# Weighting and adding the expert rows of every second tile on GpSimd instead of VectorE

## The chip, the cores and the metric

The kernel is one program on one core of a Trainium2 chip. The time is device microseconds for one execution. Engines are called by the short names of the profile: PE is TensorE (PEld its weight loads), DVE is VectorE, ACT is ScalarE, POOL is GpSimd, SP is SyncE.

## What is computed

Two transformer layers over 16 x 256 = 4096 tokens of width 128. The first layer adds to x a windowed attention and a mixture of 16 experts, of which each token takes four (`TOP` = 4), weighted by a softmax. The second adds a causal windowed attention and a feed-forward in quantized FP4. The part that the change touches is the end of the first layer and the start of the second:

```python
sel = jnp.take_along_axis(exp_out, topi[..., None], axis=2)   # four expert rows a token
fused = jnp.sum(w[..., None] * sel, axis=2)                    # weighted and added
x = x + attention0(xn) + fused
xn = _layernorm(x, axis=-1)
x = x + attention1(xn) + feed_forward1(xn)                     # attention1: 16 heads, window 64, LayerNorm on q and k
```

All is in float32.

## The kernel before

The tokens lie in 32 tiles of 128 (`NT` = 32), the residual in `X[:, x]`, one tile a column of 128 floats in each of 128 partitions. The first layer leaves the experts' outputs, sorted by expert, in the HBM tensor `slot_y`, and for each token of a tile four row numbers (`slot`) and four weights (`topw`). The residual `X` does not have the experts' part yet. It is added in `attention1`, the second attention, tile by tile and well ahead of where a tile is used.

`attention1` is one software pipeline over cycles i = -8 to 33, with no scheduler: each engine runs the same function `cycle(i)` in its own order, and semaphores tie them together. On **DVE**, cycle i does in this order:

- `maximum(i + 1)`: four reduces (L1387) over the scores of tile i + 1 that PE has made in PSUM; `max_high` (L1393)
- `moment(i)`: variances of the q and k heads of tile i + 4 (L1442), and of tile i + 8 `bn_stats` (L1446) and `bn_aggr` (L1448), the mean and variance of the LayerNorm; then a tick on `moments`, for which ScalarE waits before the two activations of `seeds`
- `max_low` (L1397), which gives PE the maxima to transpose (`m_ready`)
- `center(i + 5)` (L1431), `denominators(i - 1)` (L1403), `add(i - 2)` (L1413), `over_sums(i - 1)` (L1408)
- `add_expert(i + 9, k)` for k = 0 to 3: X = rows * weight + X, one scalar_tensor_tensor of 128 elements each (L1421), with the three operations of `deviations(i)` (L1458, L1460, L1463), `scale(i + 4)` (L1467) and `normalize(i + 8)` (L1471, ticks `xn_ready`) between them

So a tile x gets its experts in cycle x - 9, its moments in cycle x - 8, and its normalised row at the end of that cycle.

**PE** in cycle i makes the query scores of tile i + 1 (L1166 and L1173; each bank waits for the exponentials of tile i - 1, which were read from it), the head sums of tile i - 1 (L1211, L1216), the key scores of tile i (L1183, L1187, L1193; they wait for the maxima of tile i + 1, which free the banks), and the transposes and projections (L1233 to L1256). **ACT** first does `seeds(i)` (L1322, L1324), then the exponentials of tile i (L1330), then copies.

**GpSimd** (POOL) has a queue of its own. `gather(b)` issues eight indirect DMAs (L1137) for the pair b of tiles 2b and 2b + 1: four expert rows for each token of each tile, into one of four buffers in the space of `Q`. It waits until the buffer's earlier pair was added (`summed`). `add_row(x)` (L1146) adds a constant output row to `X[:, x]` once the tile has been normalised (`xn_ready`); `add(x)` on DVE needs it in cycle x + 2. The queue reads: gather pairs 1, 2 and 3, then for b = 0 to 15: add_row(2b), add_row(2b + 1), gather(b + 4) while there is one. Pair 0 is gathered at the end of the first layer (L447).

Of the kernel before, what the change touches and what calls it, by code (L numbers as in the profile page):

```python
# [12 lines left out]
P = 128  # L13
# [53 lines left out]
def bc(ap, shape):  # L67

    return ap.to_broadcast(shape)

def build(nc, io, out):
    x_d = io["L0_attn_x"].rearrange("b s d -> (b s) d")
    out_d = out.rearrange("b s d -> (b s) d")
    B, S, D = io["L0_attn_x"].shape
    T = B * S
    NT = T // P
    E, _, F = io["w1T"].shape
    TOP = 4
    NS = T * TOP // P + E
    H = 16  # L80
    HD = D // H

    ctx = ExitStack()
    with ctx:
        def sb(name, shape, dt=FP32):
            return ctx.enter_context(nc.sbuf_tensor(name, shape, dt))

        slot_x = nc.dram_tensor("slot_x", (NS * P, D), FP32, kind="Internal").ap()
        slot_y = nc.dram_tensor("slot_y", (NS * P, D), FP32, kind="Internal").ap()
        X = sb("X", [P, NT, D])  # L90
        XN = sb("XN", [P, NT, D])
        ident = sb("ident", [P, P])
        identb = sb("identb", [P, P], BF16)
        PA = ctx.enter_context(nc.psum_tensor("banks", [P, 8, 512], FP32))
        topw = sb("topw", [P, NT, TOP])
        slot = sb("slot", [P, NT, TOP], I32)
        SEG, ROWS = T // P, T // P + 15
        XT, Q = sb("XT", [P, T + 2 * SEG]), sb("Q", [P, SEG, D])
        K, V = sb("K", [P, ROWS, D]), sb("V", [P, D, ROWS])

        kept = Region(K[:].rearrange("p r d -> p (r d)")[:, 16 * D:])
        const = AttentionConstants(kept)
        I = io["L1_ffn_w_gate"].shape[0]
        wT = kept("wT", [P, 2, I])
        dT = kept("dT", [P, -(-I // P), D])
        IC, G = -(-I // P), 2 * D // HD
        raw1 = (kept("g_in", [P, 2, IC, D]), kept("d_in", [P, I]), kept("wmean", [P, G, 1]), kept("bmean", [P, G, 1]),
                kept("bv", [P, 1]), kept("bv_rep", [P, P]), kept("bout", [P, D]))
        cleared = Region(V[:].rearrange("p d r -> p (d r)")), Region(XT[:])
        V1 = [cleared[p // 3](f"V{p}", [P, 3, 4, 16, HD]) for p in range(5)]  # L110
        q2 = cleared[0]("q2", [P, 2 * (D + I) // 16, 16])
        at_queries = Region(Q[:].rearrange("p q d -> p (q d)"))
        rows1 = [[[at_queries(f"rows{p}{t}{k}", [P, D]) for k in range(TOP)] for t in range(2)] for p in range(4)]
        got1 = [[nc.alloc_semaphore(f"got{p}{t}") for t in range(2)] for p in range(4)]
        layer0(nc, io, x_d, X, XN, ident, identb, PA, topw, slot, slot_x, slot_y, NT, NS, E, F, TOP, (XT, Q, K, V),
               (const, raw1, cleared, V1, rows1, got1))
        attention1(nc, const, X, XN, ident, identb, PA, NT, (slot, topw, slot_y, TOP), (V1, rows1, got1),
                   (wT, dT) + raw1, q2)
        ffn2(nc, wT, dT, X, XN, out_d, ident, PA, NT, q2)
# [53 lines left out]
def layer0(nc, io, x_d, X, XN, ident, identb, PA, topw, slot, slot_x, slot_y, NT, NS, E, F, TOP, held, later):  # L173
# [4 lines left out]
    D, T = P, NT * P  # L178
# [21 lines left out]
    with phase(nc) as new_sem, ExitStack() as c:  # L200
        sb = lambda n, s, d=FP32: c.enter_context(nc.sbuf_tensor("z_" + n, s, d))
        sem = lambda n: new_sem("z_" + n, False)
# [172 lines left out]
        def _(pool):  # L375
# [38 lines left out]
            for t in range(NT):  # L414
                for k in range(TOP):
                    nc.gpsimd.indirect_dma_start(  # L416
                        out=slot_x, out_offset=bass.IndirectOffsetOnAxis(ap=slot[:, t, k:k + 1].bitcast(U32), axis=0),
                        in_=X[:, t], in_offset=None).then_inc(sent[t % 2], 16)
# [26 lines left out]
            for t in range(2):  # L445
                for k in range(TOP):
                    nc.gpsimd.indirect_dma_start(  # L447
                        out=rows1[0][t][k], out_offset=None, in_=slot_y,
                        in_offset=bass.IndirectOffsetOnAxis(ap=slot[:, t, k:k + 1].bitcast(U32), axis=0)
                    ).then_inc(got1[0][t], 16)  # L450

# [611 lines left out]
def attention1(nc, const, X, XN, ident, identb, PA, NT, gathered, begun, raw, q2):  # L1063
# [14 lines left out]
    with phase(nc) as new_sem, ExitStack() as c:  # L1078
# [22 lines left out]
        PT = [sb(f"PT{p}", [P, R, R, P]) for p in range(2)]  # L1101
        rden = [sb(f"rden{p}", [P, P]) for p in range(2)]
        attT = [sb(f"attT{p}", [P, P]) for p in range(2)]
        (clear, summed, xn_ready, xT_kept, row_added, proj_made, cen_ready, sq_ready, qkn_ready, qk_kept,
         v_kept) = (sem(n) for n in ("clear", "summed", "xn_ready", "xT_kept", "row_added", "proj_made", "cen_ready", "sq_ready", "qkn_ready",
                                     "qk_kept", "v_kept"))
        score_made, max_done, m_ready, turned, mT_kept = (sem(n) for n in ("score_made", "max_done", "m_ready", "turned", "mT_kept"))
        key_made, exp_done, pv_made, attT_ready, out_made, added = (
# [5 lines left out]
        projp, vmid = PA[:, 4, 0:3 * D], PA[:, 4, 3 * D:4 * D]  # L1114
        qkTp, xTp, mTp = PA[:, 5, 0:2 * D], PA[:, 5, 2 * D:3 * D], PA[:, 5, 3 * D:3 * D + 64].bitcast(BF16)
        outp, sumsT, denT = PA[:, 6, 0:D], PA[:, 7, 0:P], PA[:, 7, P:2 * P]

        def first_key(x, jj):
            return max(0, QW * (2 * (x % 2) + jj - 1))
# [5 lines left out]
        def wait(eng, sem, n):  # L1125
            if n > 0:
                eng.wait_ge(sem, n)
# [3 lines left out]
        @block.gpsimd  # L1131
        def _(pool):
            def gather(b):
                wait(pool, summed, 2 * (b - 3))
                for t in range(2):
                    for k in range(TOP):
                        nc.gpsimd.indirect_dma_start(  # L1137
                            out=rows[b % 4][t][k][:], out_offset=None, in_=slot_y,
                            in_offset=bass.IndirectOffsetOnAxis(ap=slot[:, 2 * b + t, k:k + 1].bitcast(U32), axis=0)
                        ).then_inc(got[b % 4][t], 16)  # L1140

            def add_row(x):
                pool.wait_ge(xn_ready, x + 1)
                if x == 0:
                    pool.wait_ge(row_kept, 1)
                nc.gpsimd.tensor_tensor(X[:, x], X[:, x], const.out_row[:], ALU.add).then_inc(row_added, 1)  # L1146

            gather(1)
            gather(2)
            gather(3)  # L1150
            for b in range(NB):
                add_row(2 * b)
                add_row(2 * b + 1)
                if b + 4 < NB:
                    gather(b + 4)
# [224 lines left out]
        def _(dve):  # L1380
# [32 lines left out]
                nc.vector.tensor_tensor(X[:, x], X[:, x], outp, ALU.add).then_inc(added, 1)  # L1413

            def add_expert(x, k):
                t, b = x % 2, x // 2
                if k == 0:
                    dve.wait_ge(got[b % 4][t], 16 * TOP * (b // 4 + 1))
                else:
                    tok.wait()  # L1420
                ins = nc.vector.scalar_tensor_tensor(out=X[:, x], in0=rows[b % 4][t][k][:], scalar=topw[:, x, k:k + 1],  # L1421
                                                     in1=X[:, x], op0=ALU.mult, op1=ALU.add)
                if k < TOP - 1:
                    tok.mark(ins)
                else:
                    ins.then_inc(summed, 1)
# [7 lines left out]
            def moment(i, has):  # L1434
# [6 lines left out]
                    dve.wait_ge(sq_ready, i + 5)  # L1441
                    nc.vector.tensor_reduce(mv[:, 2:2 * H + 2], csq[i % 2][:], AX.X, ALU.add).then_inc(var_ready, 1)  # L1442
                if has(i + 8):
                    dve.wait_ge(summed, i + 9)
                    tok.wait()
                    tok.mark(nc.vector.bn_stats(stats[:], X[:, i + 8]))  # L1446
                    tok.wait()
                    tok.mark(nc.vector.bn_aggr(mv[:, 0:2].rearrange("p c o -> p (c o)"), stats[:]))  # L1448
# [362 lines left out]
```

## Time and profile before

| | us |
|---|---|
| median of 3 runs | 876.32 |
| the three runs | 874.64, 876.32, 879.18 |
| the profiled execution's own time | 874.5 |
| its span | 872.8 |
| PE busy | 734.9 (84%) |
| DVE busy | 769.9 (88%) |
| ACT busy | 541.2 (62%) |
| POOL busy | 344.8 (40%) |

The second attention runs from about 407 to 716 us of the span. Times in the rows are microseconds from the span's start. "Idle before" of an engine names what ended the idle time; idle time of an engine that holds nobody up costs nothing. Matmuls are pipelined and their ends are modelled, and spans on POOL are rough.

### The profile page before, as it was taken

How to read it: one execution, taken by the hardware profiler on the slowest of the kernel's cores; microseconds unless marked ns; L12 is line 12 of the kernel's file. 1: busy time of each engine (PE TensorE's matmuls, PEld its weight loads, DVE VectorE, ACT ScalarE, POOL GpSimd, SP SyncE). 2: the span in 40 equal slices, each digit the busy share in tenths (PEclk: the TensorE clock that was granted, in tenths of full speed). 3: DMA queues.
4: the chain of work that ended last, by engine and by line, in shares of the span. 5: the costliest groups of instructions: out<-in, count | busy, mean ns of one | idle time of the engine just before them, and what ended most of it. 6: DMA issues, size and time to landing. Idle time of an engine off the chain costs nothing. (4 is left out here: it accounts for less than half of the span.)

```text
span 872.8 us, 27796 instructions
## 1 busy us (share of the span) xinstructions
PE 734.9 (84%) x9152; PEld 595.8 (68%) x9153; DVE 769.9 (88%) x1370; ACT 541.2 (62%) x1606; POOL 344.8 (40%) x350
## 2 busy tenths in 40 slices
PE   3997889999999969994469999999999967666665
PEld 2876889999999969983236666666666544554545
DVE  6778999999999999995679998999998757999995
ACT  4265777888888848863347768777767634433342
POOL 4038888888887000406777765452000000000000
PEclk9998999999999989997579999999999998999996
DMA  8914687877878776651212211110000000000000
GB/s 297 401 60 131 177 245 207 258 216 222 256 222 249 203 227 191 183 151 39 52 49 51 53 41 39 30 37 18 3 4 3 3 3 6 13 13 18 13 18 19
DMA packets 90557, 96.52 MB, mean 111 GB/s; under 512 B 12659, under 2 KB 63539, under 8 KB 90419
## 3 DMA queue, kind: packets, MB, share of 16 engines
q1 hardware_dynamic: 62354, 41.77, 15.6%
q10 hardware_dynamic: 19872, 36.18, 14.9%
q0 software_dynamic: 8192, 16.79, 6.4%
q8 instruction: 78, 1.28, 0.6%
q14 instruction: 61, 0.49, 0.2%
HBM read 65.34 MB, written 29.36 MB: 109 GB/s over the span
## 5 line engine op out<-in xcount | busy, mean ns | idle before, releaser
L416 POOL DMA_INDIRECT slot_x<-X,slot x128 | 188.2, 1471 | 77.8 <-DVEq L877 39.1
L727 ACT ACTIVATE z_hid<-banks,z_b1T 128x128 f32<-128x128 f32 x576 | 164.5, 374 | 31.9 <-PE banks L584 12.8
L595 PE MATMUL banks<-z_w2T,z_hid 128*128 x1152 | 153.9, 277 | 3.0 <-ACT z_hid L727 2.9
L584 PE MATMUL banks<-z_xT,z_w1s 128*128 128x128 f32 x1152 | 155.3, 279 | 0.0
L595 PEld LDWEIGHTS banks<-z_w2T,z_hid 128*128 128x128 f32 x1152 | 140.5, 192 | 4.8 <-issue 4.3
L584 PEld LDWEIGHTS banks<-z_xT,z_w1s 128*128 128x128 f32 x1152 | 143.4, 196 | 0.0
L1137 POOL DMA_INDIRECT Q<-slot_y,slot x120 | 114.3, 953 | 39.0 <-issue 34.0
L1387 DVE TENSOR_REDUCE a_mx<-banks 128x4 f32<-128x512 f32 x128 | 79.5, 683 | 16.3 <-PE banks L1173 15.5
L1330 ACT ACTIVATE a_PT<-banks 128x512 f32<-128x512 f32 x128 | 66.1, 603 | 20.7 <-PE banks L1193 20.4
L1322 ACT ACTIVATE a_ln<-a_mv,a_eps 128x33 f32<-128x33 f32 x36 | 11.6, 323 | 78.1 <-DVEq L1452 78.1
L1727 PE MATMUL banks<-K,f_xqT 128*128 128x352 f32 x128 | 45.1, 499 | 12.8 <-DVE f_hid L1650 12.2
L1421 DVE SCALAR_TENSOR_TENSOR X<-Q,topw,X 128x128 f32<-128x128 f32 x128 | 45.5, 355 | 11.0 <-DMA Q<-slot_y,slot 8.5
L1344 ACT ACTIVATE a_QT<-banks,K 128x128 f32<-128x128 f32 x128 | 50.4, 531 | 0.0
L572 PE MATMUL banks<-ident,z_xin 128*128 128x128 f32 x144 | 29.0, 284 | 20.2 <-DMA z_xin<-slot_x 15.3
L1146 POOL TENSOR_TENSOR X<-X,K 128x128 f32<-128x128 f32 x32 | 14.9, 478 | 76.5 <-DVE XN L1471 76.3
L1727 PEld LDWEIGHTS banks<-K,f_xqT 128*128 128x128 f32 x128 | 25.1, 207 | 27.7 <-issue 17.3
L735 ACT COPY z_yo<-banks 128x256 f32<-128x256 f32 x72 | 27.1, 376 | 23.2 <-issue 19.7
L1173 PE MATMUL banks<-a_KT,a_QT 32*64 32x128 f32 x2048 | 40.6, 284 | 0.0
L939 DVE TENSOR_TENSOR XN<-Q,K 128x4096 f32<-128x4096 f32 x9 | 39.8, 4421 | 0.0
L945 DVE TENSOR_REDUCE z_S<-XN 128x512 f32<-128x4096 f32 x9 | 39.7, 4414 | 0.1
L1173 PEld LDWEIGHTS banks<-a_KT,a_QT 32*64 32x64 f32 x2048 | 32.5, 133 | 10.1 <-issue 9.9
L1166 PE MATMUL banks<-K,identb 128*128 128x512 bf16 x128 | 36.9, 390 | 1.6 <-ACT a_PT L1330 0.3
(285 smaller groups left out, 1609.4 us busy)
## 6 DMA issues: line engine op xcount, KB each, us to landing
z_w1s<-in_w1T ACTq DMA_DIRECT2D x138, 256.0 KB
slot_x<-z_yo SPq DMA_DIRECT2D x18, 512.0 KB, 8.4
z_xin<-slot_x SPq DMA_DIRECT2D x144, 64.0 KB
slot_y<-z_yo SPq DMA_DIRECT2D x144, 64.0 KB
z_w2T<-in_w2T SPq DMA_DIRECT2D x4, 1024.0 KB, 13.3
XN<-in_L_attn_x SPq DMA_DIRECT2D x4, 512.0 KB, 6.0
slot_x<-X,slot POOLq DMA_INDIRECT x128
X<-in_L_attn_x SPq DMA_DIRECT2D x4, 512.0 KB, 8.5
```

The costliest lines, as they stand in the source:

```text
L416: nc.gpsimd.indirect_dma_start(out=slot_x, out_offset=bass.IndirectOffsetOnAxis(ap=slot[:, t, k:k + 1].bitcast(U32), axis=0), in_=X[:, t], ...
L584: last = nc.tensor.matmul(PA[:, UP[j % len(UP)], f * P:(f + 1) * P], w1s[:, j % NWB, f * P:(f + 1) * P], xT[:, j // 2 % 3, (j % 2) * P:(j ...
L595: last = nc.tensor.matmul(PA[:, 3 + u % 2, (j % 2) * D:(j % 2 + 1) * D], hid[:, j % NHID, f * P:(f + 1) * P], w2T[:, bass.ds(e, 1), f * D: ...
L727: last = nc.scalar.activation(hid[:, j % NHID, f * P:(f + 1) * P], PA[:, UP[j % len(UP)], f * P:(f + 1) * P], ACT.Gelu, bias=b1T[:, bass.d ...
L939: return made.mark(nc.vector.tensor_tensor(prod[b].rearrange("p (q w d) -> p q w d", q=2, w=W), bc(Q[:, q0:q0 + 2].unsqueeze(2), [P, 2, W, ...
L1137: nc.gpsimd.indirect_dma_start(out=rows[b % 4][t][k][:], out_offset=None, in_=slot_y, in_offset=bass.IndirectOffsetOnAxis(ap=slot[:, 2 * b ...
L1173: last = nc.tensor.matmul(PA[q0:q0 + QW, g, r * P:(r + 1) * P], QT[x % 4][at, r, q0:q0 + QW], KT[b % 3][at, w0:w0 + P], start=False, stop= ...
L1330: nc.scalar.activation(PT[x % 2][:, g].rearrange("p r q -> p (r q)"), PA[:, g], ACT.Exp).then_inc(exp_done, 1)
L1344: nc.scalar.activation(QT[x % 4][:, r], qkTp[:, 0:P], ACT.Identity, bias=const.bq4[:, r:r + 1], scale=const.gq4[:, r:r + 1])
L1387: nc.vector.tensor_reduce(mx[x % 2][:, R * g:R * g + R], PA[:, g].rearrange("p (r k) -> p r k", r=R), AX.X, ALU.max).then_inc(max_done, 1)
L1421: ins = nc.vector.scalar_tensor_tensor(out=X[:, x], in0=rows[b % 4][t][k][:], scalar=topw[:, x, k:k + 1], in1=X[:, x], op0=ALU.mult, op1=A ...
L1727: last = nc.tensor.matmul(PA[:, 1 + 2 * t + n, 0:I], xqT[i % 3][:, t], wT[:, n, 0:I], start=True, stop=True)
```

## The change

From tile 9 on, the odd tiles (9, 11, ..., 31, twelve of them) get their expert rows on GpSimd (`add_experts`), and DVE's `add_expert` returns at once for them. GpSimd multiplies all four rows by their weights in one tensor_tensor of 128 x 512 with the weights broadcast, adds two rows to two (256), one to one (128), and the result to `X[:, x]` (128), with a wait on its own semaphore `pool_summed` between them. The four rows of a tile lie side by side for that; their total space is the same. In GpSimd's queue `add_experts(2b + 3)` stands behind `add_row(2b)`. DVE's `bn_stats` of such a tile waits for `pool_summed` instead of `summed`, and `gather` waits for both.

```diff
--- before.py
+++ after.py
@@ -110,7 +110,7 @@
         V1 = [cleared[p // 3](f"V{p}", [P, 3, 4, 16, HD]) for p in range(5)]
         q2 = cleared[0]("q2", [P, 2 * (D + I) // 16, 16])
         at_queries = Region(Q[:].rearrange("p q d -> p (q d)"))
-        rows1 = [[[at_queries(f"rows{p}{t}{k}", [P, D]) for k in range(TOP)] for t in range(2)] for p in range(4)]
+        rows1 = [[at_queries(f"rows{p}{t}", [P, TOP, D]) for t in range(2)] for p in range(4)]
         got1 = [[nc.alloc_semaphore(f"got{p}{t}") for t in range(2)] for p in range(4)]
         layer0(nc, io, x_d, X, XN, ident, identb, PA, topw, slot, slot_x, slot_y, NT, NS, E, F, TOP, (XT, Q, K, V),
                (const, raw1, cleared, V1, rows1, got1))
@@ -445,7 +445,7 @@
             for t in range(2):
                 for k in range(TOP):
                     nc.gpsimd.indirect_dma_start(
-                        out=rows1[0][t][k], out_offset=None, in_=slot_y,
+                        out=rows1[0][t][:, k], out_offset=None, in_=slot_y,
                         in_offset=bass.IndirectOffsetOnAxis(ap=slot[:, t, k:k + 1].bitcast(U32), axis=0)
                     ).then_inc(got1[0][t], 16)
 
@@ -1101,8 +1101,8 @@
         PT = [sb(f"PT{p}", [P, R, R, P]) for p in range(2)]
         rden = [sb(f"rden{p}", [P, P]) for p in range(2)]
         attT = [sb(f"attT{p}", [P, P]) for p in range(2)]
-        (clear, summed, xn_ready, xT_kept, row_added, proj_made, cen_ready, sq_ready, qkn_ready, qk_kept,
-         v_kept) = (sem(n) for n in ("clear", "summed", "xn_ready", "xT_kept", "row_added", "proj_made", "cen_ready", "sq_ready", "qkn_ready",
+        (clear, summed, pool_summed, xn_ready, xT_kept, row_added, proj_made, cen_ready, sq_ready, qkn_ready, qk_kept,
+         v_kept) = (sem(n) for n in ("clear", "summed", "pool_summed", "xn_ready", "xT_kept", "row_added", "proj_made", "cen_ready", "sq_ready", "qkn_ready",
                                      "qk_kept", "v_kept"))
         score_made, max_done, m_ready, turned, mT_kept = (sem(n) for n in ("score_made", "max_done", "m_ready", "turned", "mT_kept"))
         key_made, exp_done, pv_made, attT_ready, out_made, added = (
@@ -1115,6 +1115,15 @@
         qkTp, xTp, mTp = PA[:, 5, 0:2 * D], PA[:, 5, 2 * D:3 * D], PA[:, 5, 3 * D:3 * D + 64].bitcast(BF16)
         outp, sumsT, denT = PA[:, 6, 0:D], PA[:, 7, 0:P], PA[:, 7, P:2 * P]
 
+        def on_pool(x):
+
+            return x >= 9 and x % 2 == 1
+
+        def sums_to(x):
+
+            n = sum(on_pool(y) for y in range(x + 1))
+            return n, x + 1 - n
+
         def first_key(x, jj):
             return max(0, QW * (2 * (x % 2) + jj - 1))
 
@@ -1131,11 +1140,14 @@
         @block.gpsimd
         def _(pool):
             def gather(b):
-                wait(pool, summed, 2 * (b - 3))
+                if b >= 4:
+                    mine, other = sums_to(2 * (b - 4) + 1)
+                    wait(pool, summed, other)
+                    wait(pool, pool_summed, TOP * mine)
                 for t in range(2):
                     for k in range(TOP):
                         nc.gpsimd.indirect_dma_start(
-                            out=rows[b % 4][t][k][:], out_offset=None, in_=slot_y,
+                            out=rows[b % 4][t][:, k], out_offset=None, in_=slot_y,
                             in_offset=bass.IndirectOffsetOnAxis(ap=slot[:, 2 * b + t, k:k + 1].bitcast(U32), axis=0)
                         ).then_inc(got[b % 4][t], 16)
 
@@ -1145,11 +1157,26 @@
                     pool.wait_ge(row_kept, 1)
                 nc.gpsimd.tensor_tensor(X[:, x], X[:, x], const.out_row[:], ALU.add).then_inc(row_added, 1)
 
+            def add_experts(x):
+                t, b = x % 2, x // 2
+                n = TOP * sums_to(x - 1)[0]
+                pool.wait_ge(got[b % 4][t], 16 * TOP * (b // 4 + 1))
+                got_rows = rows[b % 4][t]
+                nc.gpsimd.tensor_tensor(got_rows, got_rows, bc(topw[:, x].unsqueeze(2), [P, TOP, D]), ALU.mult).then_inc(pool_summed, 1)
+                pool.wait_ge(pool_summed, n + 1)
+                nc.gpsimd.tensor_tensor(got_rows[:, 0:2], got_rows[:, 0:2], got_rows[:, 2:4], ALU.add).then_inc(pool_summed, 1)
+                pool.wait_ge(pool_summed, n + 2)
+                nc.gpsimd.tensor_tensor(got_rows[:, 0], got_rows[:, 0], got_rows[:, 1], ALU.add).then_inc(pool_summed, 1)
+                pool.wait_ge(pool_summed, n + 3)
+                nc.gpsimd.tensor_tensor(X[:, x], X[:, x], got_rows[:, 0], ALU.add).then_inc(pool_summed, 1)
+
             gather(1)
             gather(2)
             gather(3)
             for b in range(NB):
                 add_row(2 * b)
+                if 2 * b + 3 < NT and on_pool(2 * b + 3):
+                    add_experts(2 * b + 3)
                 add_row(2 * b + 1)
                 if b + 4 < NB:
                     gather(b + 4)
@@ -1413,12 +1440,14 @@
                 nc.vector.tensor_tensor(X[:, x], X[:, x], outp, ALU.add).then_inc(added, 1)
 
             def add_expert(x, k):
+                if on_pool(x):
+                    return
                 t, b = x % 2, x // 2
                 if k == 0:
                     dve.wait_ge(got[b % 4][t], 16 * TOP * (b // 4 + 1))
                 else:
                     tok.wait()
-                ins = nc.vector.scalar_tensor_tensor(out=X[:, x], in0=rows[b % 4][t][k][:], scalar=topw[:, x, k:k + 1],
+                ins = nc.vector.scalar_tensor_tensor(out=X[:, x], in0=rows[b % 4][t][:, k], scalar=topw[:, x, k:k + 1],
                                                      in1=X[:, x], op0=ALU.mult, op1=ALU.add)
                 if k < TOP - 1:
                     tok.mark(ins)
@@ -1441,7 +1470,11 @@
                     dve.wait_ge(sq_ready, i + 5)
                     nc.vector.tensor_reduce(mv[:, 2:2 * H + 2], csq[i % 2][:], AX.X, ALU.add).then_inc(var_ready, 1)
                 if has(i + 8):
-                    dve.wait_ge(summed, i + 9)
+                    mine, other = sums_to(i + 8)
+                    if on_pool(i + 8):
+                        dve.wait_ge(pool_summed, TOP * mine)
+                    else:
+                        dve.wait_ge(summed, other)
                     tok.wait()
                     tok.mark(nc.vector.bn_stats(stats[:], X[:, i + 8]))
                     tok.wait()
```

How the order of instructions moves, at two places. The names behind "waits" are those of the first semaphores with the same number: in the kernel before, `z_const_own` on POOL is `xn_ready` and `z_x_in3` is `summed`; in the changed kernel `z_ident_ready` is `xn_ready`, `z_const_own` is `pool_summed` and `z_x_in3` is `summed`.

POOL, from the gather of pair 6 to that of pair 7, before:

```order
L1137 DMA Q<-slot_y,slot 128x128 [waits z_x_in3]
L1137 DMA Q<-slot_y,slot 128x128 x7
L1146 TENSOR_TENSOR X<-X,K 128x128 [waits z_const_own] x2
L1137 DMA Q<-slot_y,slot 128x128 [waits z_x_in3]
L1137 DMA Q<-slot_y,slot 128x128 x7
```

and changed:

```order
L1149 DMA Q<-slot_y,slot 128x128 [waits z_x_in3]
L1149 DMA Q<-slot_y,slot 128x128 x7
L1158 TENSOR_TENSOR X<-X,K 128x128 [waits z_ident_ready]
L1165 TENSOR_TENSOR Q<-Q,topw 128x512 [waits got01]
L1167 TENSOR_TENSOR Q<-Q 128x256 [waits z_const_own]
L1169 TENSOR_TENSOR Q<-Q 128x128 [waits z_const_own]
L1171 TENSOR_TENSOR X<-X,Q 128x128 [waits z_const_own]
L1158 TENSOR_TENSOR X<-X,K 128x128 [waits z_ident_ready]
L1149 DMA Q<-slot_y,slot 128x128 [waits z_x_in3]
L1149 DMA Q<-slot_y,slot 128x128 x7
```

The four operations of tile 9 stand between the two row additions; the same four stand so for each later pair.

DVE, from the end of cycle 0 to the moments of tile 9 in cycle 1, before:

```order
L1421 SCALAR_TENSOR_TENSOR X<-Q,topw,X 128x128 [waits z_best_own,z_rows_made]
L1467 TENSOR_TENSOR a_cen<-a_cen,a_rs 128x256
L1471 TENSOR_SCALAR XN<-X,a_mv,a_rs 128x128
L1421 SCALAR_TENSOR_TENSOR X<-Q,topw,X 128x128 [waits z_best_own]
L1387 TENSOR_REDUCE a_mx<-banks 128x4 [waits z_mv_ready,z_sum_made] x4
L1393 TENSOR_SCALAR a_mst<-a_mx 128x16 [waits z_shift_ready,z_stats_own]
L1442 TENSOR_REDUCE a_mv<-a_csq 128x32 [waits z_diff_ready,z_zero_stored,z_zero_ready,z_const_own,z_rows_made]
L1446 BN_STATS a_stats<-X 128x6 [waits z_best_own,z_x_in3]
L1448 BN_AGGR a_mv<-a_stats 128x2 [waits z_best_own]
```

and changed:

```order
L1500 TENSOR_TENSOR a_cen<-a_cen,a_rs 128x256 [waits z_rows_kept]
L1504 TENSOR_SCALAR XN<-X,a_mv,a_rs 128x128
L1414 TENSOR_REDUCE a_mx<-banks 128x4 [waits z_std_ready,z_stats_own] x4
L1420 TENSOR_SCALAR a_mst<-a_mx 128x16 [waits z_xn_dve,z_mv_ready]
L1471 TENSOR_REDUCE a_mv<-a_csq 128x32 [waits z_exp_ready,z_route_own,z_zero_stored,z_ident_ready,z_rows_kept]
L1479 BN_STATS a_stats<-X 128x6 [waits z_rows_made,z_const_own]
L1481 BN_AGGR a_mv<-a_stats 128x2 [waits z_rows_made]
```

Tile 9's expert operations are gone from cycle 0, and its `bn_stats` waits for GpSimd.

## Rows read from the trace of the kernel before

**Rows 1.** Busy time by stretch: PE, PEld, DVE, ACT, POOL, PE clock, DMA share, GB/s.

```profile
600.00:620.00 20.00, 19.89 (x485) 13.27 (x482) 18.90 (x54) 14.47 (x46) 1.25 (x3) 1.00 0.02 4
```

**Rows 2.** Timeline, start and duration, of an undisturbed cycle, 600 to 608 us.

```profile
600.03 2.48 DVE L1387 TENSOR_REDUCE a_mx<-banks 128x4 f32<-128x512 f32 x4
...
606.79 1.21 PE L1173 MATMUL banks<-a_KT,a_QT 32*64 32x128 f32 x64
...
607.56 0.34 DVE L1421 SCALAR_TENSOR_TENSOR X<-Q,topw,X 128x128 f32<-128x128 f32 x1
...
607.99 2.48 DVE L1387 TENSOR_REDUCE a_mx<-banks 128x4 f32<-128x512 f32 x4
```

**Rows 3.** Timeline of DVE in two cycles without expert additions.

```profile
690.01 2.48 DVE L1387 TENSOR_REDUCE a_mx<-banks 128x4 f32<-128x512 f32 x4 [1.53 <-PE banks L1173]
...
697.85 2.48 DVE L1387 TENSOR_REDUCE a_mx<-banks 128x4 f32<-128x512 f32 x4 [3.11 <-PE banks L1173]
```

**Rows 4.** Waits, 440 to 700 us: total, times, longest.

```profile
POOL X L1146 <- DVE XN L1471: 76.3, 12, 7.5
...
DVE a_mx L1387 <- PE banks L1173: 15.5, 19, 3.1
```

**Rows 5.** Groups of instructions, whole span: busy us, mean ns, idle before.

```profile
L1137 POOL DMA_INDIRECT Q<-slot_y,slot x120 | 114.3, 953 | 39.0 <-issue 34.0
...
L1421 DVE SCALAR_TENSOR_TENSOR X<-Q,topw,X 128x128 f32<-128x128 f32 x128 | 45.5, 355 | 11.0 <-DMA Q<-slot_y,slot 8.5
...
L1146 POOL TENSOR_TENSOR X<-X,K 128x128 f32<-128x128 f32 x32 | 14.9, 478 | 76.5 <-DVE XN L1471 76.3
...
L380 POOL MEMSET z_yo<- 128x1024 f32 x1 | 0.9, 944 | 0.0
```

**Rows 6.** Timeline of POOL.

```profile
407.49 0.95 POOL L1137 DMA_INDIRECT Q<-slot_y,slot  x1 [4.53 <-SPq L1078]
...
469.92 0.87 POOL L1146 TENSOR_TENSOR X<-X,K 128x128 f32<-128x128 f32 x2
470.95 0.96 POOL L1137 DMA_INDIRECT Q<-slot_y,slot  x1 [0.16 <-issue]
...
518.22 0.50 POOL L1146 TENSOR_TENSOR X<-X,K 128x128 f32<-128x128 f32 x1 [4.62 <-DVE XN L1471]
```

**Rows 7.** Timeline of DVE, cycles -1 to 1 and the start of 2.

```profile
443.44 2.48 DVE L1387 TENSOR_REDUCE a_mx<-banks 128x4 f32<-128x512 f32 x4 [1.85 <-PE banks L1173]
...
452.64 2.48 DVE L1387 TENSOR_REDUCE a_mx<-banks 128x4 f32<-128x512 f32 x4 [1.73 <-PE banks L1173]
...
460.82 2.48 DVE L1387 TENSOR_REDUCE a_mx<-banks 128x4 f32<-128x512 f32 x4 [0.75 <-PE banks L1173]
...
463.88 0.28 DVE L1446 BATCH_NORM_STATS2 a_stats<-X 128x6 f32<-128x128 f32 x1
...
464.51 0.23 DVE L1397 SCALAR_TENSOR_TENSOR a_mst<-a_mx,a_mst 128x16 bf16<-128x16 f32 x1
...
468.85 2.48 DVE L1387 TENSOR_REDUCE a_mx<-banks 128x4 f32<-128x512 f32 x4 [0.17 <-PE banks L1173]
```

**Rows 8.** Timeline of DVE and POOL, cycle 3 and the start of 4.

```profile
476.90 2.48 DVE L1387 TENSOR_REDUCE a_mx<-banks 128x4 f32<-128x512 f32 x4 [0.16 <-PE banks L1173]
...
480.60 0.76 DVE L1397 SCALAR_TENSOR_TENSOR a_mst<-a_mx,a_mst 128x16 bf16<-128x16 f32 x1
...
480.79 0.87 POOL L1146 TENSOR_TENSOR X<-X,K 128x128 f32<-128x128 f32 x2
...
485.47 2.48 DVE L1387 TENSOR_REDUCE a_mx<-banks 128x4 f32<-128x512 f32 x4 [0.16 <-PE banks L1173]
```

**Rows 9.** Timeline of PE after its idle time in cycle -1.

```profile
447.59 0.45 PE L1233 MATMUL banks<-ident,XN 128*128 128x128 f32 x1 [4.20 <-issue]
```

**Rows 10.** PE by stretch: length, busy, granted clock, DMA share, GB/s.

```profile
444.00:446.00 2.00, 0.00 (x0) 1.00 0.20 51
...
448.00:450.00 2.00, 2.00 (x8) 0.50 0.15 41
```

## Prediction

> **What bounds the kernel now.** I read the busy time by stretch first. In a stretch of the second attention without gathers PE is busy 19.89 of 20 us and DVE 18.90 [rows 1], so the sums alone would let either engine be the bound. The order of time says more. Cycle i starts when DVE takes the maxima of tile i+1 (L1387). From there PE makes the key scores, ScalarE the exponentials, PE the query scores (L1173) of the next tile, and DVE its maxima again. This loop closes in 607.99 - 600.03 = 7.96 us, and all other DVE work stands in its gaps. In that cycle DVE's last filler ends at 607.56 + 0.34 = 607.90, L1173 ends at 606.79 + 1.21 = 608.00 and the reduce starts at 607.99 [rows 2]: DVE is just in time, not late. At 690.01 to 697.85 DVE sits idle for 3.11 us and the period is still 7.84 us [rows 3]. So a filler taken from DVE is worth at most 0.12 us a cycle where the loop runs undisturbed. In all, DVE waited 15.5 us for those scores, 19 times [rows 4].
>
> Then GpSimd's queue, since it gets the work. It starts gathering at 407.49 and works through 1.25 us a gather (0.95 and 0.30 of issue) [rows 5, 6]. At 469.92 it adds the rows of tiles 6 and 7 without having waited for them, and 1.03 us later begins to gather pair 7 [rows 6]: it is behind DVE. Its first wait for DVE is that of tile 15, ended at 518.22 [rows 6]; in all there are 12 of them, 76.3 us [rows 4]. The share of time that GpSimd is idle over the stage says nothing of its state at 464 us.
>
> **The change part by part.** *Removed from DVE.* Twelve tiles (9, 11, ..., 31), four L1421 each, 48 x 0.355 [rows 5] = 17.0 us, all in even cycles. By the loop above this is filler. What it can give on the path: in the gather phase the cycles are longer than 7.96, (600.03 - 468.85) / 16 = 8.20 [rows 2, 7], and in some of them a later DVE may be the cause. If every even cycle's shorter filler cured it, 0.24 x 14 = 3.4 us; at least nothing. I take -1.0, near the undisturbed rows (0.12 for half of the cycles at most).
>
> *Added to GpSimd.* Four operations a tile over 512, 256, 128 and 128 elements. The trace has two-input additions of 128 elements only, 0.478 us alone [rows 5] and 0.87 for two [rows 6]. Upper end, all proportional to elements: 8 x 0.45 = 3.6, with the three waits on its own semaphore 3.9. Lower end, the additional 512 elements at the rate of a memset of 1024 (0.94 us) [rows 5]: 4 x 0.45 + 0.47 = 2.3. I take 3.3, near the upper end, because the addition is the nearer row, less some fixed part. The Trainium skill, "GPSIMD Engine Reference", section 3.1 (Elementwise), has 4497 ns for an addition of 2048 float32 a partition, which scaled to these 1024 elements and four starts is an estimate of about 2.8 us. With that the sum below would be 0.5 us less.
>
> *The new wait.* DVE's bn_stats of tile 9 now waits for `pool_summed`. It stands in cycle 1, at 463.88, 3.06 us after that cycle's maxima at 460.82 [rows 7]. Ahead of the four operations GpSimd has the same queue as before: 24 gathers, two rows, and so on up to the row of tile 6. Nothing in that queue depends on what the change touches, and it is already without a break. So the operations begin at 469.92 + 0.44 = 470.36 and end at about 473.7. DVE waits from 463.88 to 473.8 with the final semaphore: **+9.9 us** (8.9 to 10.5 by the ends of the duration). Behind it on DVE are the aggregate, the tick that ScalarE's seeds wait for, `max_low` and the rest of cycle 1. ScalarE's exponentials of tile 1 stand behind the seeds, PE's scores of tile 3 behind the exponentials. The whole loop is held, and nothing covers it. DVE's 1.42 us saved in cycle 0 vanish in the same wait.
>
> *Is there a second such wait?* Tile 11's bn_stats comes at 476.90 + 3.06 + 9.9 = 489.9 [rows 8], or later. GpSimd after 473.7: one row, eight gathers (10.0), one row, four operations: 473.7 + 0.5 + 10.0 + 0.5 + 3.3 = 488.0. No wait, by some 2 us. From there a pair costs GpSimd 10.87 (469.92 to 480.79 [rows 6, 8]) + 3.3 = 14.2 us against two cycles of 16 us, so the margin grows. The gathers keep theirs too: pair 7's rows, gathered from 474.2 on, are first wanted in cycle 5.
>
> *The clock.* PE's idle of 4.20 us before 447.59 goes with a granted clock that falls from 1.00 to 0.50, that is from 2.4 to 1.2 GHz [rows 9, 10]; the cycle around it took 452.64 - 443.44 = 9.20, the next 460.82 - 452.64 = 8.18 [rows 7, 9], so about 1.0 us. The new wait leaves PE idle for some 9 us, and then the scores themselves run at the low clock. I take +1.5 (0.5 to 3).
>
> *Two engines at one memory.* GpSimd's additions hold up some DVE operations. L1397 took 0.76 instead of 0.23 us with a GpSimd addition at 480.79 beside it, and that cycle took 485.47 - 476.90 = 8.57 instead of about 8.0 [rows 7, 8]. The PSUM reduces were untouched at 469.92: the four at 468.85 ended within the usual 2.48 [rows 7]. The Trainium skill, "SBUF — State Buffer", section "Who interferes with whom", says that DVE operations with two SBUF inputs are locked out for the whole GpSimd instruction and reduces are not; the trace agrees, 0.53 us on L1397. With the change GpSimd adds 3.3 us in each second cycle. Once it waits for DVE's normalisation and has no gathers left, it starts with the maxima (2.48 us) and ends where L1397 begins, so tiles 27 to 31 cost little. In the eight tiles before, it comes at any place of the cycle. A hit on L1397 costs about 0.55; a hit on the tail is partly paid by the 1.4 us that the even cycles save. I take 8 x 0.25 = +2.0, between nothing and 11 x 0.55 = 6.
>
> **Sum** on the profiled execution's own 874.5 us: 9.9 + 1.5 + 2.0 - 1.0 = +12.4, so 886.9. The median of the three runs is 876.3, 1.8 higher, and by it 888.7. I say 888.
>
> **The rivals.** (1) *Faster: DVE is the bound after all.* Then the 17.0 us come off in full, and even with the new wait and its clock the time is 874.5 - 17.0 + 9.9 + 1.5 = 868.9. It decides where the loop follows DVE's work rather than its maxima. For it: of 32 cycles only 19 show DVE waiting for the scores [rows 4]. Against it: 7.84 us with 3.11 idle [rows 3]. 3%.
>
> (2) *Slower still: every microsecond of GpSimd's arithmetic stops DVE on the path.* 11 x 3.3 = 36 less 17.0 saved: +19 beside the wait, 874.5 + 9.9 + 1.5 + 19 = 905. For it the L1397 row; against it that more than half of a DVE cycle (reduces, PSUM operands) was never held up. 8%.
>
> (3) *GpSimd's tile takes over 5.2 us*, by the broadcast weights. Then a pair (10.87 + 5.2) is longer than two cycles, and each tile waits anew. At 6.5 us: tile 9 waits 3.2 more, tile 11 1.3, and each of seven tiles after it 1.3 as well; 9.9 + 3.2 + 1.3 + 9 with the other terms +26, 900. 4%.
>
> (4) *The first wait is small*, because GpSimd is earlier than I read, and the time stays within 0.5%: 876. I see no row for it. 5%.
>
> **How the numbers follow.** The forecast has 80%. Its ends: 8.9 + 0.5 + 0 - 3.4 = +6.0, 880.5; 10.5 + 3 + 6 = +19.5, 894 or 896 by the median. I give 880.5 to 897. A measurement of this kernel tells about 0.5%, 4.4 us, from no change. Faster 3%, the same 5% (rival 4 and the forecast's lower edge), slower 92%.
>
> **What would show it.** In the profile after: DVE idle about 10 us before its bn_stats, once, released by GpSimd's last addition, at about 464 to 474 us. GpSimd's four operations at 470.4, 3.3 us in all. No such wait at tile 11. A stretch at half clock right after. Periods of 7.9 to 8.2 us at the end of the stage, not 7.2. The prediction is wrong if that single wait is missing or repeats, or if the even cycles become shorter than 7.84.

## The result, and the profile after

| | us |
|---|---|
| median after (4 runs, 891.37 to 895.48) | 892.75 |
| median before, with the run beside them (4 runs, 874.64 to 879.18) | 876.95 |
| ratio, 95% interval | 1.0184 (1.0148 to 1.0221) |
| profiled execution of after, own time and span | 893.14, 891.4 |

The change makes the kernel 16 us slower. The page of after, busy time and share of the span:

```profile
PE 743.3 (83%) x9153; PEld 600.5 (67%) x9153; DVE 765.2 (86%) x1322; ACT 541.2 (61%) x1606; POOL 376.8 (42%) x398
```

DVE has 48 instructions less, GpSimd (POOL) is busy for 32 us more. DVE's busy time is down by 5 us only, though 17.0 us of additions are gone: its other instructions take 12 us longer in all. None of these sums says why the end comes later. The waits do (440 to 720 us of after: total, times, longest):

```profile
POOL X L1158 <- DVE XN L1504: 59.5, 13, 7.7
DVE a_mx L1414 <- PE banks L1200: 30.5, 17, 3.1
...
DVE a_stats L1479 <- POOL X L1171: 7.2, 1, 7.2
```

The last row did not exist before: one wait of DVE for GpSimd. The row above it is that of [rows 4], doubled: DVE waits longer for scores, because the loop that makes them has become slower. Line numbers of after are 12 to 33 higher here: L1414 is the maxima, L1420 `max_high`, L1424 `max_low`, L1450 the experts on DVE, L1479 `bn_stats`, L1500 `scale`, L1504 `normalize`.

**The wait of tile 9.** GpSimd in after; it answers to [rows 6]:

```profile
468.31 0.94 POOL L1149 DMA_INDIRECT Q<-slot_y,slot  x1 [0.30 <-issue]
469.26 0.47 POOL L1158 TENSOR_TENSOR X<-X,K 128x128 f32<-128x128 f32 x1
469.67 1.05 POOL L1165 TENSOR_TENSOR Q<-Q,topw 128x512 f32<-128x512 f32 x1
470.80 0.72 POOL L1167 TENSOR_TENSOR Q<-Q 128x256 f32<-128x256 f32 x1
471.60 0.45 POOL L1169 TENSOR_TENSOR Q<-Q 128x128 f32<-128x128 f32 x1
472.13 0.45 POOL L1171 TENSOR_TENSOR X<-X,Q 128x128 f32<-128x128 f32 x1
```

The four operations run from 469.67 to 472.58, 2.9 us. DVE around them, the maxima of tiles 2 to 4 (cycles 1 to 3 begin with them), to be read beside [rows 7]:

```profile
462.25 2.48 DVE L1414 TENSOR_REDUCE a_mx<-banks 128x4 f32<-128x512 f32 x4 [2.77 <-PE banks L1200]
...
472.62 0.29 DVE L1479 BATCH_NORM_STATS2 a_stats<-X 128x6 f32<-128x128 f32 x1 [7.23 <-POOL X L1171]
...
480.21 2.48 DVE L1414 TENSOR_REDUCE a_mx<-banks 128x4 f32<-128x512 f32 x4 [2.77 <-PE banks L1200]
482.73 1.68 DVE L1420 TENSOR_SCALAR a_mst<-a_mx 128x16 bf16<-128x16 f32 x1
...
485.26 0.50 DVE L1424 SCALAR_TENSOR_TENSOR a_mst<-a_mx,a_mst 128x16 bf16<-128x16 f32 x1
...
489.78 2.48 DVE L1414 TENSOR_REDUCE a_mx<-banks 128x4 f32<-128x512 f32 x4 [1.25 <-PE banks L1200]
```

DVE stands idle for 7.23 us. Cycle 1 takes 480.21 - 462.25 = 17.96 us, against 468.85 - 460.82 = 8.03 before [rows 7]: +9.93. Of that, 7.3 us are the wait, and from bn_stats to the next maxima it takes 7.59 instead of 4.97, so 2.6 us more. There PE runs at the low level of its clock (stretches of after: length, PE busy, granted clock, DMA share, GB/s):

```profile
468.00:470.00 2.00, 0.00 (x0) 0.78 0.17 43
470.00:472.00 2.00, 0.00 (x0) 0.50 0.09 23
...
476.00:478.00 2.00, 2.00 (x9) 0.50 0.28 74
478.00:480.00 2.00, 2.00 (x66) 0.66 0.23 61
480.00:482.00 2.00, 2.00 (x106) 1.00 0.16 45
```

PE is idle, the clock falls from 2.4 to 1.2 GHz, and it is back only after 479 us. From bn_stats to ScalarE's exponentials it takes 1.1 us in both kernels (to 473.70 here); the 2.6 us are lost behind them, where PE does the same work at half clock.

**DVE held up beside GpSimd.** From the maxima of tile 3 to those of tile 19 (16 cycles) after takes 619.10 - 480.21 = 138.89 us, before 600.03 - 468.85 = 131.18 [rows 2, 7]: +7.7. One such cycle of after, DVE and then GpSimd:

```profile
575.99 2.48 DVE L1414 TENSOR_REDUCE a_mx<-banks 128x4 f32<-128x512 f32 x4 [1.49 <-PE banks L1200]
578.50 1.00 DVE L1420 TENSOR_SCALAR a_mst<-a_mx 128x16 bf16<-128x16 f32 x1
...
580.35 0.50 DVE L1424 SCALAR_TENSOR_TENSOR a_mst<-a_mx,a_mst 128x16 bf16<-128x16 f32 x1
...
584.88 2.48 DVE L1414 TENSOR_REDUCE a_mx<-banks 128x4 f32<-128x512 f32 x4
```

```profile
577.98 0.47 POOL L1158 TENSOR_TENSOR X<-X,K 128x128 f32<-128x128 f32 x1
578.39 1.05 POOL L1165 TENSOR_TENSOR Q<-Q,topw 128x512 f32<-128x512 f32 x1
579.52 0.72 POOL L1167 TENSOR_TENSOR Q<-Q 128x256 f32<-128x256 f32 x1
580.32 0.45 POOL L1169 TENSOR_TENSOR Q<-Q 128x128 f32<-128x128 f32 x1
```

`max_high` (L1420) starts while GpSimd multiplies and ends, at 579.50, when the multiplication has ended: 1.00 instead of 0.20 us. `max_low` (L1424) loses another 0.27 to GpSimd's third operation. Both stand on the path (PE waits for the second), and the cycle takes 8.89 us, where an undisturbed one takes 7.96 [rows 2].

The shift of the maxima of tile 31 adds up: 716.82 in after, 697.85 before, 18.97 us. That is -1.0 at the start of the stage and +2.4 in cycles -1 and 0, which differ as much between runs that do the same work there (17.4 us where both engines add, 19.3 with the layout alone, both below), +9.9 in cycle 1, +7.7 in the sixteen cycles after it, and -0.1 in the rest.

### The profile page after: what moved, and what is told of

It is laid out like the page before. It is cut to its first block and busy times, and to the rows that moved or that the text cites. A ratio compares the mean times of both kernels' runs of the same rounds, so it can differ in the third digit from the quotient of the medians.

```text
span 891.4 us, 27793 instructions
## 1 busy us (share of the span) xinstructions
PE 743.3 (83%) x9153; PEld 600.5 (67%) x9153; DVE 765.2 (86%) x1322; ACT 541.2 (61%) x1606; POOL 376.8 (42%) x398
## 5 line engine op out<-in xcount | busy, mean ns | idle before, releaser
L1414 DVE TENSOR_REDUCE a_mx<-banks 128x4 f32<-128x512 f32 x128 | 79.4, 682 | 33.6 <-PE banks L1200 30.5
L1260 PE MATMUL banks<-ident,XN 128*128 128x128 f32 x32 | 11.3, 353 | 36.3 <-issue 19.7
L1200 PEld LDWEIGHTS banks<-a_KT,a_QT 32*64 32x64 f32 x2048 | 32.6, 135 | 12.1 <-issue 12.0
L1200 PE MATMUL banks<-a_KT,a_QT 32*64 32x128 f32 x2048 | 40.4, 285 | 0.0
```

The costliest lines, as they stand in the source:

```text
L1200: last = nc.tensor.matmul(PA[q0:q0 + QW, g, r * P:(r + 1) * P], QT[x % 4][at, r, q0:q0 + QW], KT[b % 3][at, w0:w0 + P], start=False, stop= ...
L1414: nc.vector.tensor_reduce(mx[x % 2][:, R * g:R * g + R], PA[:, g].rearrange("p (r k) -> p r k", r=R), AX.X, ALU.max).then_inc(max_done, 1)
```

## The experiments

Each was timed in three rounds beside the kernel before. The difference in us behind a ratio is the ratio less one, times the median of before in those rounds (875.7, 875.2 or 873.3; 876.95 for the whole change). All edits are to the changed kernel.

**Layout only.**

```diff
         def on_pool(x):
-            return x >= 9 and x % 2 == 1
+            return False
```

> No tile is given to GpSimd; only the side-by-side layout of the rows and the changed waits of the gathers are left. My theory (the loss of about 16 us is the wait at tile 9, its clock, and GpSimd's additions blocking DVE): same as before, within 1 us. Rival (the layout or the new gather waits cost something): a good part of the 16 us shows here.

Measured 876.7, ratio 1.0017 (0.9995 to 1.0040), +1.5 us (-0.4 to 3.5): no difference clear of the noise. The rows side by side and the new waits of the gathers are not the cause of a loss of 16 us.

**Tile 9 alone.**

```diff
-            return x >= 9 and x % 2 == 1
+            return x == 9
```

> Only tile 9 is given to GpSimd. My theory: the wait of tile 9 costs 8.7 us from bn_stats to bn_stats and 2.6 us of half clock behind it, and nothing else changes: +11 us over before (+9 to +13). Rival 1 (the loss is spread evenly over the twelve tiles): +1.3 us. Rival 2 (the wait is absorbed later in the stage): +0 to +3 us.

Measured 884.9, ratio 1.0104 (1.0084 to 1.0123), +9.1 us (7.4 to 10.8), at the lower edge of what I expected. The wait alone (DVE of this run):

```profile
463.72 2.48 DVE L1414 TENSOR_REDUCE a_mx<-banks 128x4 f32<-128x512 f32 x4 [2.52 <-PE banks L1200]
...
476.11 0.29 DVE L1479 BATCH_NORM_STATS2 a_stats<-X 128x6 f32<-128x128 f32 x1 [9.25 <-POOL X L1171]
```

One tile in twelve makes more than half of the loss. The even spread (+1.3) and the absorption (+3 at most) are out.

**From tile 13.**

```diff
-            return x >= 9 and x % 2 == 1
+            return x >= 13 and x % 2 == 1
```

> The odd tiles from 13 on (ten of them) are given to GpSimd. Its queue reaches tile 13 at about 495 us, before DVE wants it at 497, so no wait of DVE for GpSimd. My theory: only the blocking of DVE is left, less what the freed DVE gives: +4 to +8 us over before. Rival (the wait of tile 9 is the whole loss and the freed DVE time is worth something): 0 to -8 us.

Measured 881.6, ratio 1.0077 (1.0057 to 1.0097), +6.7 us (5.0 to 8.5). DVE waits for GpSimd nowhere, and the kernel is still slower. This part and tile 9 alone come to 9.1 + 6.7 = 15.8, the whole change to 16.1 (13.0 to 19.4). Tile 11 is in neither; its share is not seen in this noise.

**What the freed time is worth.** The operations of `add_experts` and the waits for them are taken out; DVE still leaves out the odd tiles from 9 on.

```diff
             def add_experts(x):
...
                 pool.wait_ge(got[b % 4][t], 16 * TOP * (b // 4 + 1))
-                nc.gpsimd.tensor_tensor(got_rows, got_rows, bc(topw[:, x].unsqueeze(2), [P, TOP, D]), ALU.mult).then_inc(pool_summed, 1)
...
-                nc.gpsimd.tensor_tensor(X[:, x], X[:, x], got_rows[:, 0], ALU.add).then_inc(pool_summed, 1)
...
-                        dve.wait_ge(pool_summed, TOP * mine)
+                        dve.wait_ge(summed, other)
```

> The odd tiles from 9 on get no expert part at all, on neither engine (GpSimd only waits for the rows, so the output lacks them): this is what the freed DVE time is worth when nothing is paid for it. My theory (the loop of maxima, key scores, exponentials and query scores sets the period, DVE's fillers do not): 0 to -3 us against before. Rival (DVE is the bound of the stage): 48 x 0.355 = -17 us.

Measured 875.0, ratio 0.9990 (0.9974 to 1.0005): -0.9 us (-2.3 to +0.4) for 17.0 us of work that DVE does not do, so nothing clear of the noise. DVE at the start and the end of cycle 12 of that run, one without expert additions:

```profile
549.41 2.48 DVE L1405 TENSOR_REDUCE a_mx<-banks 128x4 f32<-128x512 f32 x4
...
557.61 2.48 DVE L1405 TENSOR_REDUCE a_mx<-banks 128x4 f32<-128x512 f32 x4 [1.50 <-PE banks L1191]
```

The freed 1.4 us of that cycle come out as 1.50 us of waiting for PE. DVE is not the bound; the rival that ends on the faster side had its chance here, with nothing to pay, and fell.

**From tile 11.**

```diff
-            return x >= 9 and x % 2 == 1
+            return x >= 11 and x % 2 == 1
```

> The odd tiles from 11 on go to GpSimd. Its queue, two cycles further on, reaches tile 11 at about 481.2 us and ends it at 484.1, where DVE wants it at 480. My theory (GpSimd's backlog of gathers shrinks by about 5 us in two cycles, so the wait shrinks with the first tile): a wait of about 4 us, 1 to 2.5 us of half clock behind it, and the blocking of the run from tile 13 (+5.8): +10 to +12.5 us over before, less than the 16 of the change. Rival (the wait belongs to the first tile given, a first use of the operations, wherever it is): about as slow as the change, +15.

Measured 886.2, ratio 1.0104 (1.0067 to 1.0141), +9.1 us (5.9 to 12.3). That is under the +10 to +12.5 that I expected, of which the interval takes in nearly all, and the rival's +15 is out. The profile shows the wait as forecast, 4.1 us where tile 9's was 7.2 or 9.3:

```profile
DVE a_stats L1479 <- POOL X L1171: 4.1, 1, 4.1
```

**One pair earlier in GpSimd's queue.**

```diff
-                if 2 * b + 3 < NT and on_pool(2 * b + 3):
-                    add_experts(2 * b + 3)
+                if 2 * b + 5 < NT and on_pool(2 * b + 5):
+                    add_experts(2 * b + 5)
```

> The change with each tile's four operations one pair earlier in GpSimd's queue: those of tile 9 behind the row of tile 4, at about 459.5 to 462.4 us, before DVE wants them at 464; all twelve tiles stay on GpSimd. My theory (the wait is the place in a queue that is behind, not the operations): no wait of DVE for GpSimd, only the blocking of DVE, +5 to +9 us over before and 7 to 11 faster than the change. Rival (GpSimd's work on twelve tiles is too much for it and DVE waits wherever it stands): a wait again, +12 to +16.

Measured 882.9, ratio 1.0119 (1.0086 to 1.0153), +10.4 us (7.5 to 13.4). Tile 9's sum is ready in time, with all twelve tiles on GpSimd (its last operation, and DVE's bn_stats, which has no wait):

```profile
461.80 0.46 POOL L1171 TENSOR_TENSOR X<-X,Q 128x128 f32<-128x128 f32 x1
```

```profile
463.38 0.28 DVE L1479 BATCH_NORM_STATS2 a_stats<-X 128x6 f32<-128x128 f32 x1
```

So the wait was one of place in a queue that was behind, and the rival is out by the trace, though the interval reaches into its +12 to +16. What is left is more than I expected (+5 to +9), though the interval takes in the upper part of that, and the gain on the change is 5.7 us (16.1 - 10.4), not 7 to 11. Two tiles more than in the run from 13 stand where DVE can be held up; that they make the difference was not tested.

**GpSimd adds beside DVE, for nothing.** From tile 13 on, both engines do the sums; GpSimd's go to a scratch tile, and DVE never waits for them.

```diff
+        scr = sb("scr", [P, TOP, D])
...
-            return x >= 9 and x % 2 == 1
+            return x >= 13 and x % 2 == 1
...
-                nc.gpsimd.tensor_tensor(got_rows, got_rows, bc(topw[:, x].unsqueeze(2), [P, TOP, D]), ALU.mult).then_inc(pool_summed, 1)
+                nc.gpsimd.tensor_tensor(scr[:], got_rows, bc(topw[:, x].unsqueeze(2), [P, TOP, D]), ALU.mult).then_inc(pool_summed, 1)
...
             def add_expert(x, k):
-                if on_pool(x):
-                    return
```

> From tile 13 on GpSimd does its four operations for the odd tiles on the gathered rows, but into a scratch tile that nobody reads, and DVE does all its own additions as before and never waits for GpSimd. This is the blocking without the freed DVE time. My theory: DVE operations are held up as in the run from tile 13 (+5.8 us), and without the freed time a little more of it reaches the end: +6 to +11 us. Rival (the run from tile 13 is slow because the sums come late, not because DVE is blocked): 0 to +1 us.

Measured 885.5, ratio 1.0096 (1.0062 to 1.0130), +8.4 us (5.4 to 11.4). Work whose result nobody waits for costs no less than the real change from tile 13. DVE's 1370 instructions, the same as before, take 779.6 us in it instead of 769.9. It is GpSimd's activity beside DVE, not a late sum.

**Fills instead of additions.** From tile 13 on nobody adds, GpSimd fills a scratch tile five times, and DVE does not wait for the fills.

```diff
-                nc.gpsimd.tensor_tensor(got_rows, got_rows, bc(topw[:, x].unsqueeze(2), [P, TOP, D]), ALU.mult).then_inc(pool_summed, 1)
...
-                nc.gpsimd.tensor_tensor(X[:, x], X[:, x], got_rows[:, 0], ALU.add).then_inc(pool_summed, 1)
+                for _ in range(5):
+                    wait(pool, pool_summed, n)
+                    n += 1
+                    nc.gpsimd.memset(scr[:], 0.0).then_inc(pool_summed, 1)
```

> From tile 13 on no engine adds the experts of the odd tiles (the output lacks them), and GpSimd does in the place of its four operations five fills of a 128x512 scratch tile, some 2.6 us that only write. Theory 1 (what blocks is the whole of GpSimd's instruction, whatever it does): DVE is held as in the run from tile 13, +4 to +8 us over before. Theory 2 (operations with two inputs in SBUF are blocked by GpSimd's reads alone, and only max_high and normalize, one-input tensor_scalars, are blocked by writes too, each until the current fill of 0.5 us ends): max_low and the experts' additions keep their 0.23 and 0.35, max_high takes up to 0.7, +0 to +4 us.

Measured 873.4, ratio 0.9996 (0.9979 to 1.0013), -0.3 us (-1.8 to 1.1): nothing. GpSimd and DVE in cycle 13 of that run:

```profile
566.35 2.87 POOL L1167 MEMSET a_scr<- 128x512 f32 x5
```

```profile
563.97 2.48 DVE L1410 TENSOR_REDUCE a_mx<-banks 128x4 f32<-128x512 f32 x4 [1.34 <-PE banks L1196]
566.49 0.46 DVE L1416 TENSOR_SCALAR a_mst<-a_mx 128x16 bf16<-128x16 f32 x1
567.67 0.23 DVE L1420 SCALAR_TENSOR_TENSOR a_mst<-a_mx,a_mst 128x16 bf16<-128x16 f32 x1
```

The fills last as long as the four operations (2.87 us). `max_high` (here L1416) is held until the first one ends, 0.46 us; `max_low` (L1420), right under the fills, takes its usual 0.23, as it does in all five odd cycles from 9 to 17. So theory 2 stands: two-input operations wait for GpSimd's reads, not for its writes, and the one-input `max_high` waits for a fill too, but only for its 0.53 us, where a multiplication takes 1.05.

**From tile 17, and from tile 17 beside the maxima.**

```diff
-            return x >= 9 and x % 2 == 1
+            return x >= 17 and x % 2 == 1
```

and, for the second,

```diff
                 pool.wait_ge(got[b % 4][t], 16 * TOP * (b // 4 + 1))
+                pool.wait_ge(score_made, 4 * (x - 8) + 4)
```

> The odd tiles from 17 on (eight of them). The profile of the change shows 0.7 to 1.5 us of blocking, mostly of max_high, for each tile up to 27 and nearly none for the last two. My theory: six blocked tiles, +3 to +5 us over before.

> The same eight tiles, but GpSimd waits for the query scores of tile x - 8 before its four operations, so that they start together with the four maxima of DVE, which read PSUM and are never held up. My theory: of the 2.9 us some 2.5 stand beside the maxima and only the last addition meets max_high (0.4 us): 0 to +2 us over before, at least 2 us faster than the run without this wait. Rival (the additions cost through the time that GpSimd takes, or through late gathers, wherever they stand): no difference between the two, +3 to +5.

Measured 880.1, ratio 1.0047 (1.0024 to 1.0069), +4.1 us, and 877.1, ratio 1.0017 (0.9989 to 1.0045), +1.5 us (-1.0 to 3.9). The two intervals just overlap, so the times alone don't settle it. The traces do. The eleven cycles from the maxima of tile 8 to those of tile 19 take 600.03 - 510.52 = 89.51 us in the kernel before, and 89.1 to 89.8 in the four runs in which GpSimd adds no experts there. The first of the two takes 604.19 - 508.93 = 95.26 us (DVE):

```profile
508.93 2.48 DVE L1414 TENSOR_REDUCE a_mx<-banks 128x4 f32<-128x512 f32 x4 [0.37 <-PE banks L1200]
...
604.19 2.47 DVE L1414 TENSOR_REDUCE a_mx<-banks 128x4 f32<-128x512 f32 x4
```

and the second 604.17 - 513.72 = 90.45 us (DVE):

```profile
513.72 2.48 DVE L1415 TENSOR_REDUCE a_mx<-banks 128x4 f32<-128x512 f32 x4 [0.50 <-PE banks L1201]
...
604.17 2.48 DVE L1415 TENSOR_REDUCE a_mx<-banks 128x4 f32<-128x512 f32 x4
```

The same operations stand differently in it (both engines, cycle 10 of the second):

```profile
538.67 2.48 DVE L1415 TENSOR_REDUCE a_mx<-banks 128x4 f32<-128x512 f32 x4
538.90 1.04 POOL L1166 TENSOR_TENSOR Q<-Q,topw 128x512 f32<-128x512 f32 x1 [3.17 <-PE banks L1201]
540.02 0.74 POOL L1168 TENSOR_TENSOR Q<-Q 128x256 f32<-128x256 f32 x1
540.84 0.45 POOL L1170 TENSOR_TENSOR Q<-Q 128x128 f32<-128x128 f32 x1
541.18 0.20 DVE L1421 TENSOR_SCALAR a_mst<-a_mx 128x16 bf16<-128x16 f32 x1
541.37 0.46 POOL L1172 TENSOR_TENSOR X<-X,Q 128x128 f32<-128x128 f32 x1
```

The multiplication and nearly all of both additions among the rows pass under the four reduces from PSUM, and `max_high` keeps its 0.20 us. Of the blocking little is left (neither `max_high` nor `max_low` takes over 0.28 us in these eleven cycles), and within the noise the kernel is as fast as before, not faster, since what DVE was freed of was worth nothing clear of the noise. The profiled executions as wholes took 877.64 and 878.32 us; the second was 5.5 us behind at the first maxima already (446.53 against 441.05), ahead of all that the wait moves.

The wait moved the operations in two ways at once: under the reduces, and from odd cycles into even ones, where DVE has 1.4 us to spare. Cycle 19 of the run in which both engines add tells the two apart. It is odd, DVE has its full load, and GpSimd's operations begin with the reduces (both engines, `max_high` is L1422 here):

```profile
617.53 2.48 DVE L1416 TENSOR_REDUCE a_mx<-banks 128x4 f32<-128x512 f32 x4
617.73 1.04 POOL L1167 TENSOR_TENSOR a_scr<-Q,topw 128x512 f32<-128x512 f32 x1
...
620.04 0.20 DVE L1422 TENSOR_SCALAR a_mst<-a_mx 128x16 bf16<-128x16 f32 x1
620.18 0.45 POOL L1173 TENSOR_TENSOR a_scr<-a_scr,K 128x128 f32<-128x128 f32 x1
```

It takes 625.49 - 617.53 = 7.96 us, the undisturbed period, so the place under the reduces is enough by itself. No run was faster than the kernel before by more than the noise, not even those that leave expert additions out.

## Why the prediction was right, and where it was not

The direction, the mechanism of the largest part and the range held: 888 was forecast, 880.5 to 897, and 892.75 came. The sum on the profiled execution's own time was +12.4; the change is +16.1 (13.0 to 19.4). That it came as near as this is in part luck: in the profiles the wait was 7.3 us for the 9.9 of the sum, the clock 2.6 for 1.5, and the blocking less the freed time 7.7 for 1.0, so that a term too large stood beside two too small.

- *DVE is just in time, its fillers are worth next to nothing* (-1.0, 0 to -3.4): shown, -0.9 for all of it.
- *One new wait, at tile 9, none at tile 11* (+9.9, 8.9 to 10.5): right in place and cause, and it came once. Its size was under the bounds in the profile of after, 7.3 us, because GpSimd ended at 472.6, not 473.7, and DVE arrived at 465.3, not 463.9; in the run with tile 9 alone it was 9.3, within them.
- *Duration of the four operations* (3.3): 2.9 us. The multiplication of 512 elements took 1.05 us and the addition of 256 took 0.72, where proportion to 128 elements gives 1.8 and 0.9. The estimate from the Trainium skill, "GPSIMD Engine Reference", section 3.1 (Elementwise), about 2.8, was nearer than my nearest row.
- *The clock* (+1.5, 0.5 to 3): 2.6, within its bounds. I had priced it by a cycle that had it for its transposes and projections; behind the wait it lasted into the query scores, which are on the path (PE in after, where L1200 is the L1173 of [rows 2] with its 1.21 us):

```profile
476.71 1.91 PE L1193 MATMUL banks<-K,identb 128*128 128x512 bf16 x4
478.56 1.58 PE L1200 MATMUL banks<-a_KT,a_QT 32*64 32x128 f32 x64
```

- *Two engines at one memory* (+2.0): **this step failed.** The sixteen cycles behind the wait lost 7.7 us, the freed time already counted; that is over the term's own upper bound of 6 as well. I had written that "a hit on L1397 costs about 0.55; a hit on the tail is partly paid by the 1.4 us that the even cycles save". Two things in it were wrong. `max_high`, a one-input tensor_scalar ahead of `max_low`, is held too: by 0.7 to 1.5 us in five of the tiles, because the operation in its way is the multiplication of 1.05 us and not an addition of 0.45. In two more, tiles 15 and 27, the multiplication meets `max_low`, 1.08 and 1.34 us instead of 0.23; I had put tile 27 among those that cost little (DVE, cycle 17 of after):

```profile
613.73 1.34 DVE L1424 SCALAR_TENSOR_TENSOR a_mst<-a_mx,a_mst 128x16 bf16<-128x16 f32 x1
```

And GpSimd's operations for tiles 15 to 27 do not fall in the even cycles. They follow the row of tile 2b, which waits for the end of cycle 2b - 8, and with gathers in the queue they come in cycle 2b - 7, an odd one, where DVE has its full load. The even cycles have the slack, the odd ones the blocking. (Those of tile 11 fall in cycle 2. Those of tiles 29 and 31 start at the end of an even cycle, pass on under the next reduces, and cost next to nothing, as forecast.) [rows 8] showed one 0.53 us hit by additions only, and I took its size for that of a multiplication.

Of the rivals, the faster one (17.0 us come off) fell with the run in which nobody adds. The one in which every microsecond of GpSimd stops DVE, 905, is out as well: the operations of nine tiles, some 26 us (9 x 2.9), stand in the sixteen cycles that lost 7.7. The other two did not occur.

The Trainium skill, "SBUF — State Buffer", section "Who interferes with whom", describes what was seen: reduces are not held, two-input operations wait for reads only, and a tensor_scalar in a two-port mode waits for writes too. The trace agrees: 2.48 us for four reduces under a multiplication, 0.23 for `max_low` under fills and 0.50 to 1.34 under GpSimd's multiplication and additions, 0.46 for `max_high` under a fill; in which mode `max_high` ran, no trace shows. Read for each of DVE's operations instead of for one, it would have put `max_high` on my list.

## What to carry to other kernels

Before work is moved off a busy engine, take it away without putting it anywhere: here 17 us less on an engine that was 94% busy gave 0.9 us, not clear of the noise, and the rest of the change could only lose. An in-order queue that is idle for most of a stage can still be behind at the moment that counts, so read its backlog at the first use; one place earlier in the queue removed the wait. And where GpSimd must read SBUF beside VectorE, put it under VectorE's work from PSUM: the same operations cost 5.7 us over eleven cycles in one place and 0.9 in another, of which the move from odd to even cycles may have its part, and nothing in the one full cycle shown.

## What the hardware showed that was not expected

- In cycle 2 of after `max_high`, a DVE operation on 16 elements, recorded as started at 482.73, ended at 484.41: GpSimd's row addition began 0.15 us after that start and its multiplication 0.41 us later, and DVE got nothing in between. A recorded start on DVE is no sign that it has the memory.
- A GpSimd fill of 128x512 took 0.53 us and held `max_high` for 0.26 us at most; five of them in a row, 2.87 us, cost the kernel nothing.
